# Shared experts of a two-layer kernel: gate and up products as three float32r products of split operands

## The chip, the cores and the metric

The kernel runs on one core of a Trainium2 chip. The metric is the device time of one execution in microseconds (us); the median of several executions counts. The engines are TensorE (PE; its weight loads are listed as PEld), VectorE (DVE), ScalarE (ACT), GpSimd (POOL) and SyncE (SP), which here only issues transfers.

## The reference, cut to what matters

Two layers over 2048 tokens of width 256. Each layer adds an attention over 1601 context rows and a feed-forward part to the tokens. The feed-forward part of the first layer is a mixture of experts: 16 routed experts, two per token, and two shared experts that see every token.

```python
flat = x.reshape(-1, Dx)                       # layer-normed tokens, 2048 x 256
logits = flat @ gate_w                         # 16 experts, two chosen per token, capacity 320
...
def _swiglu(x, w1, w3, w2):
    return jax.nn.silu(x @ w1) * (x @ w3) @ w2
shared = jax.vmap(lambda w1, w3, w2: _swiglu(flat, w1, w3, w2))(sw1, sw3, sw2)
out = out + shared.mean(0)                     # sw1, sw3: 2 x 256 x 512; sw2: 2 x 512 x 256
```

## The kernel before

The program is a sequence of stages, each a block with one hand-written instruction list per engine, tied by semaphores. `build` calls them in order: attention of layer 0 (0 to 655 us), `route_and_share` (655 to 862), `run_experts`, `combine_and_attend` and `feed_forward`. Only `route_and_share` is touched.

*Head.* VectorE normalises the tokens in four groups of four tiles of 128 (`Norm.on_vector`: statistics of group g, then the normalisation of group g − 1). TensorE turns each group so that the width lies on the partitions: eight turns f, two for each group, into the four PSUM halves of `gu` (lines 1044 to 1052). A turn f of 4 or more waits until half f − 4 has been copied (`t_free`). ScalarE copies each half to `tokT` (line 1136) and raises `t_free`. After all eight, TensorE forms the routing logits, `gate_w` against `tokT` in float32 (lines 1056 to 1060), in four column groups of the array.

*Units.* The shared experts run as 32 units: four blocks of 512 tokens, in each two experts times four slices of 128 hidden columns. A unit n is two pairs of float32 products of 128x128 by 128x512 (`sw1` and `sw3`, two width chunks each, line 1078) into one of two `gu` buffers. ScalarE takes the SiLU of the first half (line 1146), VectorE multiplies it with the second into `hidden` (line 1170, "unit's product"), and unit n + 2 waits for that (`h_done`). After unit 1 of the next block, "down" products of a block (line 1092) are added to the tokens by VectorE (line 1175). The list `EVENTS` fixes this order: units 0 to 7, units 8 and 9, down 0, units 10 to 17, down 1, units 18 to 25, down 2, units 26 to 31, down 3.

*Routing beside the units.* After unit 0, TensorE turns the logits (line 1106). VectorE then runs gating steps, a few per unit (`finish_gates`, `best_gate` twice, `order_keys`, `lay_keys`), between the units' products. After unit 6 TensorE turns the keys (line 1112). From unit 7 on a binary search for each expert's capacity limit runs in 32 rounds, 16 for the high half of the key and 16 for the low: VectorE counts (line 1236), TensorE sums the counts with one product of one column (line 1068), VectorE takes the next step (lines 1246 and 1247). A round follows each half unit, or each half tile of a down product. Between rounds 15 and 16 VectorE rewrites the keys (`lower_keys`). After down 1 come the slots (`place`), after unit 19 the addresses (`address`), and at the nine events after that, nine steps that prepare the next layer's ternary weights (`NextLayer.on_vector`). With the addresses GpSimd scatters token rows to `slots_in` by 32 indirect transfers (line 1037).

*Transfers.* SyncE issues the gate weights, six loads of shared weights (512 KB each), the constants, four zero fills of `slots_in` (1280 KB each, from a zeroed tile) and then the next layer's loads, all on one queue.

## Time and profile before

| | us |
|---|---|
| median of 3 executions | 1369.22 (1366.15 to 1372.34) |
| profiled execution, its own time | 1372.92 |
| its span | 1371.1 |
| TensorE busy | 1254.0 (91%) |
| VectorE busy | 822.5 (60%) |
| ScalarE busy | 692.7 (51%) |
| GpSimd busy | 117.9 (9%) |

The page of the profile gives shares over all stages, and the chain that ended last reaches back only through the last stage, so neither tells what a change in `route_and_share` is worth. That is read from stretches of time, the timeline and what the idle time before an instruction ended with (in square brackets). Matmuls overlap in the pipeline: the distance between starts is the cost of one in a stream, its own duration is longer. A float32 product appears as two records. PEclk is the TensorE clock granted, 1.00 being 2.4 GHz and 0.50 being 1.2 GHz.

### The profile page before, as it was taken

To read this page: it belongs to the slowest core of one execution; us is meant where nothing else is said; L and a number is where in the kernel's file an instruction comes from. 1 tells how busy PE (TensorE), PEld (TensorE's weight loads), DVE (VectorE), ACT (ScalarE), POOL (GpSimd) and SP (SyncE) were. 2 spreads that over 40 slices of the span, in tenths; PEclk is the share of its full clock that TensorE was granted. 3 is DMA by queue.
4 is the path that set the end of the run, shared out by engine and by line. 5 is a ranking of instruction groups with operands and counts; after the bars stand their busy time and mean duration, and the time that the engine had idled before them with its cause. 6 is when DMAs were issued, how large, how long until landed. Compare 5 with 4: busy or idle time off the path is not lost. (4 is left out here: it accounts for less than half of the span.)

```text
span 1371.1 us, 21365 instructions
## 1 busy us (share of the span) xinstructions
PE 1254.0 (91%) x8155; PEld 704.5 (51%) x8156; DVE 822.5 (60%) x1701; ACT 692.7 (51%) x949; POOL 117.9 (9%) x127
## 2 busy tenths in 40 slices
PE   6979999999999999999699999799999977999646
PEld 3534444444444444443355655577777755788415
DVE  4867999999999999990565542111111145322597
ACT  4326777777777777779310011122222214455495
POOL 3300000000000000000000073000000054000200
PEclk9887999999999999999799999899999997999879
DMA  6490000000000000000810021445445244000001
GB/s 202 82 201 29 13 13 13 13 14 13 14 14 13 13 13 14 2 1 2 313 66 1 0 81 43 159 136 172 164 136 172 90 72 62 1 0 1 20 0 62
DMA packets 55887, 83.36 MB, mean 61 GB/s; under 512 B 8829, under 2 KB 35453, under 8 KB 55294
## 3 DMA queue, kind: packets, MB, share of 16 engines
q1 hardware_dynamic: 51660, 73.05, 17.4%
q0 software_dynamic: 3072, 8.39, 3.2%
q8 instruction: 56, 0.92, 0.3%
q10 hardware_dynamic: 1074, 0.79, 0.2%
q14 instruction: 25, 0.20, 0.1%
HBM read 57.23 MB, written 24.25 MB: 59 GB/s over the span
## 5 line engine op out<-in xcount | busy, mean ns | idle before, releaser
L749 DVE TENSOR_REDUCE max_part<-ring 128x1 f32<-128x512 f32 x768 | 479.0, 684 | 41.8 <-PE ring L503 40.0
L714 ACT ACTIVATE probs<-scores 128x1024 f32<-128x1024 f32 (+1 forms) x416 | 421.2, 1026 | 105.0 <-PE scores L535 95.2
L535 PE MATMUL scores<-q_aug,k_aug 52*128 52x512 f32 (+1 forms) x832 | 291.5, 459 | 8.9 <-DVE parts L729 8.0
L503 PE MATMUL ring<-k_aug,q_aug 50*128 50x512 f32 x768 | 282.9, 457 | 3.6 <-DVE k_aug L743 1.9
L549 PE MATMUL acc<-probs,values 128*32 128x256 f32 (+1 forms) x3328 | 267.5, 394 | 2.4 <-ACT acc_sb L702 0.4
L503 PEld LDWEIGHTS ring<-k_aug,q_aug 50*128 50x128 f32 x768 | 120.2, 188 | 166.8 <-DVE max_part L749 126.1
L1552 DVE TENSOR_TENSOR ehidden<-esilu,egu 128x320 f32<-128x320 f32 x64 | 31.2, 488 | 205.6 <-ACT esilu L1515 205.6
L1456 PE MATMUL egu<-slot_rowsT,ew 128*128 128x320 f32 x512 | 143.1, 438 | 2.6 <-DMA ew<-in_ew 2.6
L549 PEld LDWEIGHTS acc<-probs,values 128*32 128x32 f32 (+1 forms) x3328 | 66.5, 108 | 133.2 <-issue 82.9
L535 PEld LDWEIGHTS scores<-q_aug,k_aug 52*128 52x128 f32 (+1 forms) x832 | 116.5, 183 | 27.7 <-ACT probs L714 13.3
L1078 PE MATMUL gu<-tokT,sw_sb 128*128 128x512 f32 x256 | 119.4, 611 | 4.4 <-DVE hidden L1170 4.3
L1456 PEld LDWEIGHTS egu<-slot_rowsT,ew 128*128 128x128 f32 x512 | 97.7, 192 | 44.7 <-issue 6.9
L1845 PE MATMUL o_bank<-v,z 128*128 128x256 f32 (+1 forms) x416 | 105.6, 381 | 0.0
L1146 ACT ACTIVATE silu<-gu 128x512 f32<-128x512 f32 x32 | 19.0, 597 | 145.1 <-PE gu L1078 141.4
L1515 ACT ACTIVATE esilu<-egu 128x320 f32<-128x320 f32 x64 | 28.0, 437 | 116.7 <-PE egu L1456 116.7
L1078 PEld LDWEIGHTS gu<-tokT,sw_sb 128*128 128x128 f32 x256 | 47.2, 195 | 56.6 <-issue 48.6
L1845 PEld LDWEIGHTS o_bank<-v,z 128*128 128x128 f32 (+1 forms) x416 | 72.9, 191 | 6.3
L1467 PE MATMUL ey_bank<-ew,ehidden 128*128 128x256 f32 x256 | 59.5, 385 | 3.6 <-DVE ehidden L1552 2.6
L434 POOL TENSOR_TENSOR x_tok<-x_tok,head_out 128x256 f32<-128x256 f32 x16 | 11.8, 735 | 582.1 <-DVE head_out L783 582.1
L1092 PE MATMUL y_bank<-sw_sb,hidden 128*128 128x256 f32 x256 | 58.5, 383 | 2.4 <-DVE hidden L1170 1.4
L1774 POOL DMA_INDIRECT got<-slots_out,fetch x32 | 33.6, 1051 | 280.9 <-SPq L1719 271.5
L1467 PEld LDWEIGHTS ey_bank<-ew,ehidden 128*128 128x128 f32 x256 | 47.3, 190 | 11.9 <-issue 4.4
(252 smaller groups left out, 1234.7 us busy)
## 6 DMA issues: line engine op xcount, KB each, us to landing
ew<-in_ew SPq DMA_DIRECT2D x48, 512.0 KB, 4.7
q_aug<-q_parts SPq DMA_DIRECT2D x90, 64.0 KB, 2.3
slots_in<-zeros SPq DMA_DIRECT2D x4, 1280.0 KB, 15.2
q_parts<-parts SPq DMA_DIRECT2D x8, 512.0 KB, 12.6
slot_rows<-slots_in SPq DMA_DIRECT2D x32, 128.0 KB, 4.1
slots_out<-y_sb SPq DMA_DIRECT2D x32, 128.0 KB, 1.8
k_aug<-k_parts SPq DMA_DIRECT2D x18, 200.1 KB, 8.2
k_parts<-parts SPq DMA_DIRECT2D x6, 512.0 KB, 5.7
```

What stands on the lines that cost most here:

```text
L503: last = pe.matmul(b[:, :], q_aug[at:at + ROWS_MASKED, slot, pair, qt * P:(qt + 1) * P], k_aug[at:at + ROWS_MASKED, HG // 2 * g + pair, k ...
L535: last = pe.matmul(scores[pair][0:rows, par, :], k_aug[at:at + ROWS_ALL, HG // 2 * g + pair, t * P:t * P + rows], q_aug[at:at + ROWS_ALL, ...
L549: last = pe.matmul(acc[HEAD_PE * h:HEAD_PE * (h + 1), cols], values[0:rows, g, t, h, :], probs[slot][0:rows, h, cols], start=(t == 0 and h ...
L714: act.activation(probs[slot][0:rows, 2 * pair:2 * pair + 2, :], scores[pair][0:rows, :, :], ACT.Exp, scale=SCORE_SCALE).then_inc(score_fre ...
L749: dve.tensor_reduce(part[:, qt, 2 * pair + par, k:k + 1], b[:, :], AX.X, ALU.max).then_inc(ring_free, 1)
L1078: last = pe.matmul(gu[n % 2][:, j, :], w[:, s, c, f * P:(f + 1) * P], tokT[:, c, blk * BANK:(blk + 1) * BANK], start=(c == 0), stop=(c == ...
L1092: last = pe.matmul(y_bank[tt % 2][:, 0:D], hidden[blk % 2][:, u, tt * P:(tt + 1) * P], sw2[:, s, f, :], start=(u == 0), stop=(u == UB - 1))
L1456: last = pe.matmul(gu[f % 2][:, j, 0:CAP], w[i][:, c, f * P:(f + 1) * P], rowsT[i][:, c, :], start=(c == 0), stop=(c == DC - 1))
L1467: last = pe.matmul(y_bank[t][:, 0:D], hidden[i][:, f, t * P:(t + 1) * P], w2[i][:, f, :], start=(f == 0), stop=(f == FC - 1))
L1552: dve.tensor_tensor(hidden[i][:, f, :], silu[f % 2][:, :], gu[f % 2][:, 1, 0:CAP], ALU.mult).then_inc(h_done, 1)
L1774: pool.indirect_dma_start(out=got[k][:, t, :], out_offset=None, in_=slots_out_dram[:, :], in_offset=bass.IndirectOffsetOnAxis(ap=route["fe ...
L1845: last = pe.matmul(o_bank[tt][:, 0:D], z[i][0:rows, t, tt * P:(tt + 1) * P], v[0:rows, t, :], start=(t == 0), stop=(t == KT - 1))
```

## The change

The tokens and the gate and up weights of the shared experts are each held as two float32r parts: a high part, rounded by a copy on ScalarE, and a low part, the difference. A float32 product becomes three float32r products into the same accumulator: high times high, high weight times low token, low weight times high token.

- ScalarE's copy of a turned half writes `tok_hi` and raises `tok_rounded`; VectorE subtracts (`take_low`) into `tok_lo` and raises `t_free`. The subtraction for group 0 stands before the statistics of the last group, those for groups 1 to 3 after the last normalisation.
- The routing logits stay float32 and take both parts, twice the products.
- The weights are loaded into `hidden[1]` (unused until block 1), rounded by ScalarE (`round_weights`; expert 0 before the logits' copy, expert 1 after it) and subtracted by VectorE (expert 0) and GpSimd (expert 1) in `split_weight`. TensorE waits for the parts of an expert in block 0 only; VectorE waits for all before it first writes `hidden[1]`.
- The loads of `sw2` move behind those of `sw1` and `sw3`. The zeroed tile shrinks from 2560 to 128 columns a partition and is read 20 times by each zero fill.

```diff
--- before.py
+++ after.py
@@ -924,16 +924,18 @@
         m = Memory(nc, scope)
         ident = keep["ident"]
         norm = Norm(m, "ln2", normed)
-        tokT = m.sb("tokT", [P, DC, N])
-        sw1, sw3 = (m.sb(n, [P, SHARED, DC, F]) for n in ("sw1_sb", "sw3_sb"))
+        tok_hi, tok_lo = (m.sb(n, [P, DC, N], F32R) for n in ("tok_hi", "tok_lo"))
+        sw_lo = [m.sb(n, [P, SHARED, DC, F], F32R) for n in ("sw1_sb", "sw3_sb")]
+        sw_hi = [m.sb(n, [P, SHARED, DC, F], F32R) for n in ("sw1_hi", "sw3_hi")]
         sw2 = m.sb("sw2_sb", [P, SHARED, FC, D])
 
         gate_w, gate_b = m.sb("gate_w_sb", [P, DC, GATE_PE]), m.sb("gate_b_rows", [P, E])
         logitsT = m.sb("logitsT", [P, BANK])
         const = m.sb("const", [P, C_ALL])
-        zeros = m.sb("zeros", [P, 2560])
+        zeros = m.sb("zeros", [P, D // 2])
         silu = [m.sb(f"silu{i}", [P, BANK]) for i in range(2)]
         hidden = [m.sb(f"hidden{i}", [P, SHARED * FC, BANK]) for i in range(2)]
+        sw_raw = [[hidden[1][:, DC * (2 * s + w):DC * (2 * s + w + 1), :] for s in range(SHARED)] for w in range(2)]
         gu = [m.ps(f"gu{i}", [P, 2, BANK]) for i in range(2)]
         y_bank = [m.ps(f"y_bank{i}", [P, BANK]) for i in range(2)]
         small = m.ps("small", [P, BANK])
@@ -958,7 +960,8 @@
 
         sh_in, gate_in, const_in = m.sem("sh_in"), m.sem("gate_in"), m.sem("const_in")
         zero_set, zero_out = m.sem("zero_set"), m.sem("zero_out")
-        t_full, t_free = m.sem("t_full"), m.sem("t_free")
+        t_full, tok_rounded, t_free = m.sem("t_full"), m.sem("tok_rounded"), m.sem("t_free")
+        SW_AT = DC * NORM_GROUPS
         gate_zero, gated, gated_copied = m.sem("gate_zero"), m.sem("gated"), m.sem("gated_copied")
         logits_ready, shifted, expd = m.sem("logits_ready"), m.sem("shifted"), m.sem("expd")
         gu_ready, silu_done, h_done = m.sem("gu_ready"), m.sem("silu_done"), m.sem("h_done")
@@ -1005,21 +1008,27 @@
 
         block = scope.enter_context(nc.Block())
 
+        def split_weight(engine, s, w):
+            low, high, raw = (x.rearrange("p c f -> p (c f)") for x in (sw_lo[w][:, s], sw_hi[w][:, s], sw_raw[w][s]))
+            engine.tensor_tensor(low, raw, high.bitcast(F32), ALU.subtract).then_inc(t_free, 1)
+
         @block.sync
         def _(sp):
             sp.wait_ge(gate_zero, 1)
             sp.dma_start(gate_w[:, :, 0:E], a["gate_w"].rearrange("(c p) e -> p c e", p=P)).then_inc(gate_in, 16)
             sp.dma_start(gate_b[:, :], a["gate_b"].partition_broadcast(P)).then_inc(gate_in, 16)
             for s in range(SHARED):
-                sp.dma_start(sw1[:, s], a["sw1"][s].rearrange("(c p) f -> p c f", p=P)).then_inc(sh_in, 16)
-                sp.dma_start(sw3[:, s], a["sw3"][s].rearrange("(c p) f -> p c f", p=P)).then_inc(sh_in, 16)
+                for w, name in zip(sw_raw, ("sw1", "sw3")):
+                    sp.dma_start(w[s], a[name][s].rearrange("(c p) f -> p c f", p=P)).then_inc(sh_in, 16)
+            for s in range(SHARED):
                 sp.dma_start(sw2[:, s], a["sw2"][s].rearrange("(c p) f -> p c f", p=P)).then_inc(sh_in, 16)
             sp.dma_start(const[:, :], a["const"]).then_inc(const_in, 16)
 
             sp.wait_ge(zero_set, 1)
             for i in range(SLOTS * D // (P * 2560)):
                 r = P * 2560 // D
-                sp.dma_start(slots_in_dram[i * r:(i + 1) * r, :].rearrange("(p k) d -> p (k d)", p=P), zeros[:, :]
+                sp.dma_start(slots_in_dram[i * r:(i + 1) * r, :].rearrange("(p k) (a n) -> p (k a) n", p=P, a=2),
+                             zeros[:, :].rearrange("p (o n) -> p o n", o=1).broadcast_to([P, 2 * r // P, D // 2])
                              ).then_inc(zero_out, 16)
             layer.load(sp, a)
             sp.wait_ge(zero_out, 16 * (SLOTS * D // (P * 2560)))
@@ -1029,6 +1038,10 @@
             pool.memset(gate_w[:, :, :], 0.0).then_inc(gate_zero, 1)
             pool.wait_ge(gate_zero, 1)
             pool.memset(zeros[:, :], 0.0).then_inc(zero_set, 1)
+            pool.wait_ge(t_free, SW_AT + 2)
+            for w in range(2):
+                pool.wait_ge(tok_rounded, SW_AT + 2 + w + 1)
+                split_weight(pool, 1, w)
             pool.wait_ge(zero_out, 16 * (SLOTS * D // (P * 2560)))
             pool.wait_ge(idx_ready, TOP)
             pool.wait_ge(norm.norm_done, NT)
@@ -1054,11 +1067,13 @@
             pe.wait_ge(gate_in, 32)
 
             for c in range(DC):
-                for j in range(BLOCKS):
-                    last = pe.matmul(small[GATE_PE * j:GATE_PE * (j + 1), :], gate_w[:, c, :], tokT[:, c, j * BANK:(j + 1) * BANK],
-                                     start=(c == 0), stop=(c == DC - 1), tile_position=(0, GATE_PE * j))
+                for part in (tok_hi, tok_lo):
+                    for j in range(BLOCKS):
+                        last = pe.matmul(small[GATE_PE * j:GATE_PE * (j + 1), :], gate_w[:, c, :],
+                                         part[:, c, j * BANK:(j + 1) * BANK].bitcast(F32),
+                                         start=(c == 0 and part is tok_hi), stop=(c == DC - 1 and part is tok_lo),
+                                         tile_position=(0, GATE_PE * j))
             last.then_inc(gated, 1)
-            pe.wait_ge(sh_in, 16 * 3 * SHARED)
             pe.wait_ge(const_in, 16)
 
             def search_round(n):
@@ -1073,10 +1088,14 @@
                 s, f = divmod(u, FC)
                 if n >= 2:
                     pe.wait_ge(h_done, n - 1)
-                for j, w in enumerate((sw1, sw3)):
-                    for c in range(DC):
+                for j in range(2):
+                    if blk == 0 and f == 0:
+                        pe.wait_ge(tok_rounded, SW_AT + 2 * s + j + 1)
+                        pe.wait_ge(t_free, SW_AT + 2 * s + j + 1)
+                    products = [(w[j], tok, c) for c in range(DC) for w, tok in ((sw_hi, tok_hi), (sw_hi, tok_lo), (sw_lo, tok_hi))]
+                    for i, (w, tok, c) in enumerate(products):
                         last = pe.matmul(gu[n % 2][:, j, :], w[:, s, c, f * P:(f + 1) * P],
-                                         tokT[:, c, blk * BANK:(blk + 1) * BANK], start=(c == 0), stop=(c == DC - 1))
+                                         tok[:, c, blk * BANK:(blk + 1) * BANK], start=(i == 0), stop=(i == len(products) - 1))
                     if j == 1:
                         last.then_inc(gu_ready, 1)
                     search_round(first_round + j)
@@ -1133,10 +1152,19 @@
                 if c == 0 and g + 1 < NORM_GROUPS:
                     norm.on_scalar(act, g + 1)
                 act.wait_ge(t_full, f + 1)
-                act.activation(tokT[:, c, g * BANK:(g + 1) * BANK], gu[f % 4 // 2][:, f % 2, :], ACT.Copy
-                               ).then_inc(t_free, 1)
+                act.activation(tok_hi[:, c, g * BANK:(g + 1) * BANK], gu[f % 4 // 2][:, f % 2, :], ACT.Copy
+                               ).then_inc(tok_rounded, 1)
+
+            def round_weights(s):
+                act.wait_ge(sh_in, 16 * 3 * SHARED)
+                for w in range(2):
+                    act.activation(sw_hi[w][:, s].rearrange("p c f -> p (c f)"),
+                                   sw_raw[w][s].rearrange("p c f -> p (c f)"), ACT.Copy).then_inc(tok_rounded, 1)
+
+            round_weights(0)
             act.wait_ge(gated, 1)
             act.activation(logitsT[:, :], small[:, :], ACT.Copy).then_inc(gated_copied, 1)
+            round_weights(1)
             act.wait_ge(shifted, 1)
             act.activation(gates[:, :, :], work[:, :, :], ACT.Exp).then_inc(expd, 1)
             for n in range(UB * BLOCKS):
@@ -1164,6 +1192,9 @@
 
             def unit(n):
                 dve.wait_ge(silu_done, n + 1)
+                if n == UB:
+
+                    dve.wait_ge(t_free, SW_AT + 2 * SHARED)
                 if n >= 2 * UB:
 
                     dve.wait_ge(y_ready, 4 * (n // UB - 1))
@@ -1304,7 +1335,19 @@
                     dve.tensor_tensor(route["send"][k][:, :], col[:, :], dummy, ALU.add).then_inc(idx_ready, 1)
                     dve.wait_ge(idx_ready, k + 1)
 
-            norm.on_vector(dve, x_tok)
+            def take_low(g):
+                for f in range(DC * g, DC * (g + 1)):
+                    dve.wait_ge(tok_rounded, f + 1)
+                    cols = slice(g * BANK, (g + 1) * BANK)
+                    dve.tensor_tensor(tok_lo[:, f % DC, cols], gu[f % 4 // 2][:, f % 2, :], tok_hi[:, f % DC, cols].bitcast(F32),
+                                      ALU.subtract).then_inc(t_free, 1)
+
+            norm.on_vector(dve, x_tok, before=lambda g: take_low(0) if g == NORM_GROUPS - 1 else None)
+            for g in range(1, NORM_GROUPS):
+                take_low(g)
+            for w in range(2):
+                dve.wait_ge(tok_rounded, SW_AT + w + 1)
+                split_weight(dve, 0, w)
             dve.wait_ge(gate_in, 32)
             dve.wait_ge(const_in, 16)
             shift_logits()
```

## Rows read from the trace of the kernel before

**Rows 1.** Busy time in stretches: stretch, length, busy (x instructions) by engine, granted clock, DMA.
```profile
670.63:674.20 3.57, 3.57 (x16) 0.59 (x16) 0.00 (x0) 0.00 (x0) 0.00 (x0) 0.50 1.02 430
...
778.72:797.32 18.60, 16.08 (x39) 6.96 (x38) 14.48 (x33) 1.82 (x4) 4.08 (x4) 0.91 0.06 22
797.32:847.12 49.80, 48.39 (x147) 27.26 (x146) 16.59 (x23) 6.54 (x11) 31.36 (x28) 1.00 0.22 77
```
**Rows 2.** Groups by line: operation, shapes, count, busy us and mean ns, idle before.
```profile
L1078 PE MATMUL gu<-tokT,sw_sb 128*128 128x512 f32 x256 | 119.4, 611 | 4.4 <-DVE hidden L1170 4.3
```
**Rows 3.** Timeline, ScalarE, units near the end: start us, us, engine, line, operation.
```profile
838.88 0.60 ACT L1146 ACTIVATE silu<-gu 128x512 f32<-128x512 f32 x1 [2.84 <-PE gu L1078]
842.31 0.60 ACT L1146 ACTIVATE silu<-gu 128x512 f32<-128x512 f32 x1 [2.84 <-PE gu L1078]
```
**Rows 4.** Timeline, TensorE: products of float32r operands in the attention stage.
```profile
20.29 0.39 PE L487 MATMUL scores<-parts,sel_q 128*128 128x512 f32 x1
20.52 0.40 PE L487 MATMUL scores<-parts,sel_k 128*128 128x512 f32 x1
```
**Rows 5.** Timeline, TensorE and VectorE: search rounds beside half units.
```profile
737.29 0.38 PE L1068 MATMUL small<-cnt,const 128*128 128x1 f32 x2 [1.48 <-DVE r L1236]
...
739.33 0.28 PE L1068 MATMUL small<-cnt,const 128*128 128x1 f32 x2
...
741.27 0.28 PE L1068 MATMUL small<-cnt,const 128*128 128x1 f32 x2
...
739.65 0.16 DVE L1246 TENSOR_SCALAR inc<-small 128x1 f32<-128x1 f32 x1 [1.03 <-PE small L1068]
...
740.44 0.68 DVE L1170 TENSOR_TENSOR hidden<-silu,gu 128x512 f32<-128x512 f32 x1
```
**Rows 6.** Timeline, head of the stage up to the turned keys.
```profile
666.34 1.38 DVE L899 TENSOR_SCALAR ln_normed<-x_tok,ln_meanvar,ln_rstd 128x256 f32<-128x256 f32 x4
...
669.98 0.60 ACT L1136 ACTIVATE tokT<-gu 128x512 f32<-128x512 f32 x1 [0.26 <-PE gu L1051]
670.63 3.64 PE L1058 MATMUL small<-tokT,gate_w_sb 128*32 128x512 f32 x16 [0.69 <-ACT tokT L1136]
...
678.47 0.60 PE L1106 MATMUL small<-ident,logitsT 128*128 128x128 f32 x4
...
694.01 0.69 DVE L1170 TENSOR_TENSOR hidden<-silu,gu 128x512 f32<-128x512 f32 x1
...
702.20 0.38 PE L1112 MATMUL wide<-ident,hi_tok 128*128 128x128 f32 x2
```
**Rows 7.** Durations of like operations, by line: min/median/max ns, or busy us and mean.
```profile
L1170 DVE TENSOR_TENSOR hidden<-silu,gu x32: 671/686/689, 683.0 to 846.4; 128x512 f32<-128x512 f32 x32
...
L681 ACT ACTIVATE q_aug<-scores x3: 592/592/592, 20.7 to 25.2; 48x512 fp32r<-48x512 f32 x3
...
L2146 ACT ACTIVATE squares<-h 128x1024 f32 (+1 forms) x16 | 16.6, 1040 | 0.0
...
L427 POOL TENSOR_TENSOR x_tok<-x_tok,bv_rows 128x256 f32<-128x256 f32 x16 | 11.0, 722 | 31.1 <-DVE probs L899 31.1
...
L1707 DVE TENSOR_SCALAR ff_w<-ff_w,w_scale x2: 1276/1278/1280, 802.3 to 825.5; 128x2048 f32<-128x2048 f32 x2
```
**Rows 8.** Timeline, TensorE: unit 21 after the hole.
```profile
792.00 5.26 PE L1078 MATMUL gu<-tokT,sw_sb 128*128 128x512 f32 x8 [2.52 <-DVE hidden L1170]
```
**Rows 9.** Transfers: shared weights with their landing times, zero fill, the last scatter.
```profile
L1016 SPq DMA_DIRECT2D sw_sb<-in_sw x2: 468/468/469, 657.4 to 659.3; - x2
...
DMA to landing us min/median/max: 4.4/7.0/9.4
...
slots_in<-zeros SPq DMA_DIRECT2D x4, 1280.0 KB, 15.2
...
836.09 0.96 POOL L1037 DMA_INDIRECT slots_in<-ln_normed,send  x1 [0.30 <-issue]
```

## The prediction, made before the changed kernel was run

> **What bounds the kernel now.** The change touches one stage of one core's program, so I read the stage first, by the view of busy time in stretches [rows 1]. TensorE is busy nearly throughout, 48.39 of 49.80 us in the last long stretch before 847.12; only that from 778.72 to 797.32 has a real hole (16.08 of 18.60). What fills it is line 1078, the gate and up products: 256 records, so two for each of the 128 float32 products [rows 2]. With nothing in the way one unit (four products, eight records) ends every 842.31 − 838.88 = 3.43 us, seen at the SiLU that waits for it [rows 3]. A record thus takes 0.429 us and a float32 product of 512 columns 0.858 us.
>
> What is *not* TensorE's there shows in the timeline. In the search rounds one half unit and one tiny count product alternate every 741.27 − 739.33 = 1.94 us, and VectorE waits 1.03 us for TensorE in a round [rows 5]; TensorE sets the pace. Elsewhere VectorE does: TensorE waits 1.48 us for the count of round 16 [rows 5], 2.52 us for unit 19's product [rows 8], and in units 1 to 6 it follows the gating steps. Time taken off TensorE is worth something only outside those.
>
> **The new products.** Each of the four products of a unit becomes three float32r products over the same 512 columns. The trace has such products: line 487 multiplies float32r operands of 128x128 by 128x512, one record each, and in a stream two of them start at 20.29 and 20.52, 0.23 us apart [rows 4]. Bounds: half a float32 record, 0.215, if those 0.23 hold an overhead that a longer stream hides; and a whole one, 0.43, if the new products should not go in one pass. I take 0.23, the same shape and type. A unit is 12 x 0.23 = 2.76 us instead of 3.43: 0.67 less, a half unit 1.38, 0.34 less. If it all counted, 32 x 0.67 = 21 us.
>
> The Trainium skill, page "TensorE: Matmul & The Clock Gate", section "Back-to-back issue gap", gives some 0.13 us per product of 512 columns for a stream of pairs of weight load and product. The 0.23 us of [rows 4], such a stream, contradict it, so the row stands. By that figure a unit would take 12 x 0.13 = 1.6 us, an estimate from the page, and the twelve whole units that count below would give some 14 us more.
>
> **The head of the stage.** ScalarE's copy out of PSUM now writes the high part and VectorE subtracts it for the low part: 8 more subtractions of 128x512, 0.69 us each as line 1170's product (same shape, one operand in PSUM) [rows 7]. The rounding itself costs ScalarE nothing new: a copy that writes float32r takes 592 ns [rows 7]. But the PSUM halves and TensorE's way to the gate are now freed by VectorE. The first two subtractions stand before the last statistics and push the last normalisation (666.34 [rows 6]) back 1.3 us; the next two come after it, the last turns wait for them, and the last two follow the last copies. Stepping through the queues with 0.69 us a subtraction and 0.60 a copy: last normalisation ends at 669.0, third pair of turns copied by 670.1, the last two turns copied at 671.3 and 672.2, last subtraction at 672.9. Before, the last copy ended at 669.98 + 0.60 = 670.6 and the gate began at 670.63 [rows 6]. So the gate begins 2.3 us later.
>
> The gate itself is doubled (high and low part, both as float32): 32 records for 16. Before, 16 took 3.64 us [rows 6] at a granted clock of 0.50, that is 1.2 GHz [rows 1]; gate and unit 0 together took 678.47 − 670.63 = 7.84 us [rows 6]. At 2.4 GHz they would have taken half of 3.43 plus 3.43 = 5.15, so the low level cost 2.7. After: 3.43 + 2.76 + 2.7 = 8.9 us, 1.1 more. The logits are turned 2.3 + 1.1 = 3.4 us later, near 681.9. Bounds: without the low level 0.7, with all of the gate in it (6.86 + 2.76) 4.1.
>
> Weights: four roundings on ScalarE of 128x1024 (1.04 us as line 2146), two subtractions on VectorE (at most 2 x 1.37) and two on GpSimd, at most four times line 427's 0.72 us each [rows 7]. The loads they need were issued by 659.3 and landed in 9.4 us at most, 668.7 [rows 9]; expert 0's parts are then ready by 676, while the gate should run until 679, so they are hidden. Queued behind ScalarE's new wait are the copy of the logits (needed after unit 0) and the exponential. The second expert's roundings delay the exponential only if they end after the logits are shifted: they end near 682, the shift near 683. GpSimd ends by 687, and unit 4 needs it near 695. If the loads came 4 us later, each further us would cost one.
>
> The zero fill now reads a short row many times; its writes fall from runs of 10 KB to 512 B. Four transfers landed in 15.2 us each (median) around 662 to 681 [rows 9]; even five times that ends before 760, and their first user, the scatter, starts after 780. SyncE's later loads queue behind them, the first used near 783. I cost this at nothing.
>
> **From the turned logits to the search.** Before: 678.47 to 702.20, 23.7 us [rows 6]. VectorE's gating steps and the products between them stay; unit 5 may start when the product begun at 694.01 is done, 16.2 us after the turned logits [rows 6]; then units 5 and 6 need 2 x 2.76. That is 16.2 + 5.5 = 21.7, 2.0 less. The search starts 3.4 − 2.0 = 1.4 us later than before.
>
> **The search and after.** Of 32 rounds 22 stand beside half units. Two of these save nothing: round 0 waits for the first count, and round 16 for the step between the key halves (the stall grows from 1.48 by what the half unit lost). VectorE allows the rest: from the start of a round to its end it needs 741.12 − 739.65 = 1.47 us with a unit's product in it [rows 5], against 1.38 + 0.22 = 1.60 on TensorE (0.22 is 1.94 less four records). So 20 x 0.34 = 6.8 us. The down products (the other ten rounds) are unchanged. Units 18 and 19: 2 x 0.67 = 1.3. Units 20 and 21 end at VectorE's address and weight-sum steps: 0. Units 22 to 31: 10 x 0.67 = 6.7; a unit's SiLU and product (0.60 + 0.69) overlap the next unit, and VectorE's product and 1.28 us step of the next layer [rows 7], 1.97 together, fit in 2.76. The scatter on GpSimd issued last at 836.09 [rows 9], 25 us before the stage's end, and moves forward by 6.7 with its addresses; the stage's end moves 12, so it still ends some 20 us ahead.
>
> **The clock.** After the hole of 2.52 us the eight records of unit 21 took 5.26 us instead of 3.43 [rows 8], in a stretch with granted clock 0.91 [rows 1]; the 1.48 us stall left no such mark. Shorter units widen holes: round 16's to 1.8, those of units 2 and 3 to 1.6 or so, unit 21's to 3.2. Unit 21's is hidden by the weight sums. For the others I add 1 us (bounds 0 and 5).
>
> **Sum.** 1.4 − 6.8 − 1.3 − 6.7 + 1.0 = −12.4 us. The profiled execution took 1372.92 us (span 1371.1, 1.8 around it) and would take 1360.5; it lay 3.7 above the median of the runs, 1369.22. On the median: 1356.8, say 1357. With 0.215 us a product the same sum gives −16.9, 1352.
>
> **Rivals.**
> *The clock falls repeatedly*, in units 1 to 4 and after round 16: 4 more, 1361. For: [rows 8]; each fall doubles a unit of 2.76. Against: the 1.48 us stall without a mark. 0.12.
> *VectorE paces the search.* If a round with a product really takes VectorE 1.9 us, the 6.8 are lost: 1364. For: 1.47 is not far from 1.60. Against: VectorE idles in every round now [rows 5]. 0.06.
> *Bigger gain:* the gating steps hide less than I read and all 32 units count: 21 − 3.4 = 18, so 1351, or 1348 without the low level. 0.08.
> *Slower:* a float32r product takes 0.43 us, as a float32 record does. Then a unit is 5.16; it decides from 3.43/12 = 0.286 us. Twenty halves cost 0.86 each, twelve units 1.73 each, so 17 + 21, with the head some 45 us: 1414. Against: line 487 [rows 4]. 0.03.
> *The change does nothing:* the doubled gate and the splits on the path eat a gain that the rows overstate, 1366 to 1371. 0.03.
>
> **Numbers.** Forecast 0.68, own range 1352 to 1362. Leaving out the slower rival, the idle one and the ends, the range is 1349 to 1364. About 0.5% (7 us) is what a measurement of this kernel can tell from no change. Faster: the forecast but for its upper end, clock and bigger gain, 0.86; same, with VectorE's rival, 0.10; slower 0.04.
>
> **What would show it.** Right: SiLUs 2.76 us apart at the end of the stage; rounds 1.6 us apart; logits turned 3 us later, keys 1 to 2 us; the stage 12 to 13 us shorter, nothing else moved. Wrong: a wait for weights in front of unit 0 or unit 4; rounds bound by VectorE; a granted clock of 0.50 inside units 1 to 8; float32r records more than 0.24 us apart, or less than 0.22.

## The result, and the profile after

The changed kernel takes 1363.24 us (median of 11 executions, 1359.41 to 1387.58) against 1372.23 for the kernel before (11, 1366.15 to 1375.98); the ratio is 0.994, 95% interval 0.992 to 0.996. That is 8.1 us less, with an interval of 5.4 to 10.8; the medians alone lie 9.0 apart. A second series gave 0.993 (0.991 to 0.995), 9.3 us. Forecast were 12.4 us less. The direction was right, and most of the mechanism; the size was too large, and one term that was put at nothing is not nothing.

The first profiled execution of the changed kernel (1387.58 us, span 1385.8) was disturbed in the attention stage, ahead of the change, and is left out of the ratio. I therefore compare offsets from the first instruction of the changed stage, VectorE's memset of `ln_eps`, and show the rows of a second execution (span 1360.6, its own time 1362.41). Its timeline, start us and duration, with that memset of the kernel before ahead of it; these answer to [rows 6]:

```profile
655.34 0.06 DVE L904 MEMSET ln_eps<- 128x1 f32 x1 [1.20 <-PEq L101]
...
654.98 0.06 DVE L904 MEMSET ln_eps<- 128x1 f32 x1 [1.20 <-PEq L101]
...
672.65 1.93 PE L1072 MATMUL small<-tok_hi,gate_w_sb 128*32 128x512 f32 x8 [1.41 <-DVE tok_lo L1342]
...
679.41 4.74 POOL L1013 TENSOR_TENSOR sw_sb<-hidden,sw_hi 128x1024 fp32r<-128x1024 f32 x2 [24.09 <-ACT sw_hi L1161]
...
680.42 0.60 PE L1125 MATMUL small<-ident,logitsT 128*128 128x128 f32 x4
...
681.61 0.42 DVE L1213 TENSOR_REDUCE col<-logits 128x16 f32<-128x256 f32 x1
682.07 2.36 DVE L1214 TENSOR_TENSOR work<-logits,col 128x256 f32<-128x256 f32 x1
...
686.89 0.69 DVE L1201 TENSOR_TENSOR hidden<-silu,gu 128x512 f32<-128x512 f32 x1 [0.36 <-ACT silu L1174]
...
704.26 0.38 PE L1131 MATMUL wide<-ident,hi_tok 128*128 128x128 f32 x2
```

The gate begins at +17.67 (672.65 − 654.98) where it began at +15.29: TensorE now waits for VectorE's last low part. And one row is odd: the subtraction at line 1214, which takes the row maxima off the logits, takes 2.36 us for 256 columns. It begins just behind the start of GpSimd's second weight subtraction (681.8) and ends at 684.43, just behind its end (679.41 + 4.74 = 684.15; the row holds both). In the kernel before the same step took 0.42:

```profile
680.12 0.42 DVE L1183 TENSOR_TENSOR work<-logits,col 128x256 f32<-128x256 f32 x1
```

Two search rounds and the last units, which answer to [rows 5] and [rows 3], and the group that answers to [rows 2] (name, count, busy us and mean ns, idle before):

```profile
738.75 0.28 PE L1083 MATMUL small<-cnt,const 128*128 128x1 f32 x2
738.89 0.48 PE L1097 MATMUL gu<-tok_hi,sw_hi 128*128 128x512 f32 x1
739.20 0.40 PE L1097 MATMUL gu<-tok_lo,sw_hi 128*128 128x512 f32 x1
739.44 0.39 PE L1097 MATMUL gu<-tok_hi,sw_sb 128*128 128x512 f32 x1
739.67 0.40 PE L1097 MATMUL gu<-tok_hi,sw_hi 128*128 128x512 f32 x1
...
740.36 0.28 PE L1083 MATMUL small<-cnt,const 128*128 128x1 f32 x2
...
831.58 0.60 ACT L1174 ACTIVATE silu<-gu 128x512 f32<-128x512 f32 x1 [2.12 <-PE gu L1097]
834.30 0.60 ACT L1174 ACTIVATE silu<-gu 128x512 f32<-128x512 f32 x1 [2.12 <-PE gu L1097]
...
L1097 PE MATMUL gu<-tok_hi,sw_hi 128*128 128x512 f32 x128 | 54.5, 426 | 7.6 <-DVE hidden L1201 7.6
```

Products start 0.23 us apart, rounds 1.61 (before 1.94), units end 2.72 apart (before 3.43). The stage as a whole, in us from its start, where "turned" means turned on TensorE, "sum of sizes" is TensorE's product that adds up the next layer's weight sizes, between units 21 and 22, and "last addition" is VectorE's last addition of a down product. The second profiles of each kernel differ from the first, and why is the matter of the experiments:

| | before | before, 2nd | after, 1st | after, 2nd |
|---|---|---|---|---|
| gate begins | 15.29 | 14.99 | 17.67 | 17.67 |
| logits turned | 23.13 | 20.38 | 27.05 | 25.44 |
| first gated product (`hidden`, unit 0) | 27.66 | 24.91 | 33.53 | 31.90 |
| count product of round 0 | 49.08 | 46.32 | 53.13 | 51.50 |
| of round 16 | 81.95 | 79.19 | 83.67 | 82.05 |
| of round 31 | 111.17 | 108.42 | 110.13 | 106.95 |
| addresses turned | 130.33 | 127.58 | 127.90 | 124.69 |
| sum of sizes | 141.76 | 138.97 | 139.32 | 136.11 |
| last SiLU | 190.41 | 187.64 | 182.51 | 179.32 |
| last addition | 205.90 | 203.13 | 198.00 | 194.81 |
| from there to the end | 509.84 | 510.46 | 510.86 | 510.81 |

### The profile page after: what moved, and what is told of

Its sections match the earlier page's. It is cut to its first block and busy times, and to the rows that moved or that the text cites. A ratio compares the mean times of both kernels' runs of the same rounds, so it can differ in the third digit from the quotient of the medians.

```text
span 1385.8 us, 21674 instructions
## 1 busy us (share of the span) xinstructions
PE 1259.9 (91%) x8299; PEld 737.1 (53%) x8300; DVE 832.7 (60%) x1711; ACT 696.6 (50%) x953; POOL 120.3 (9%) x129
## 5 line engine op out<-in xcount | busy, mean ns | idle before, releaser
L535 PE MATMUL scores<-q_aug,k_aug 52*128 52x512 f32 (+1 forms) x832 | 303.1, 474 | 9.4 <-DVE parts L729 8.4
L503 PE MATMUL ring<-k_aug,q_aug 50*128 50x512 f32 x768 | 292.6, 470 | 4.4 <-DVE max_part L749 2.3
L549 PE MATMUL acc<-probs,values 128*32 128x256 f32 (+1 forms) x3328 | 277.8, 408 | 2.2 <-ACT acc_sb L702 0.4
L503 PEld LDWEIGHTS ring<-k_aug,q_aug 50*128 50x128 f32 x768 | 123.9, 194 | 174.9 <-DVE max_part L749 136.5
L535 PEld LDWEIGHTS scores<-q_aug,k_aug 52*128 52x128 f32 (+1 forms) x832 | 121.1, 190 | 28.6 <-ACT probs L714 13.3
L1097 PE MATMUL gu<-tok_hi,sw_hi 128*128 128x512 f32 x128 | 55.0, 430 | 7.9 <-DVE hidden L1201 7.9
L1111 PEld LDWEIGHTS y_bank<-sw_sb,hidden 128*128 128x128 f32 x256 | 47.6, 190 | 9.2 <-DVE hidden L1201 1.8
```

The lines of the kernel that those rows point to most:

```text
L503: last = pe.matmul(b[:, :], q_aug[at:at + ROWS_MASKED, slot, pair, qt * P:(qt + 1) * P], k_aug[at:at + ROWS_MASKED, HG // 2 * g + pair, k ...
L535: last = pe.matmul(scores[pair][0:rows, par, :], k_aug[at:at + ROWS_ALL, HG // 2 * g + pair, t * P:t * P + rows], q_aug[at:at + ROWS_ALL, ...
L549: last = pe.matmul(acc[HEAD_PE * h:HEAD_PE * (h + 1), cols], values[0:rows, g, t, h, :], probs[slot][0:rows, h, cols], start=(t == 0 and h ...
L1097: last = pe.matmul(gu[n % 2][:, j, :], w[:, s, c, f * P:(f + 1) * P], tok[:, c, blk * BANK:(blk + 1) * BANK], start=(i == 0), stop=(i == l ...
L1111: last = pe.matmul(y_bank[tt % 2][:, 0:D], hidden[blk % 2][:, u, tt * P:(tt + 1) * P], sw2[:, s, f, :], start=(u == 0), stop=(u == UB - 1))
```

## The experiments

Two theories of what is missing. Theory A: the sum of the prediction holds, but VectorE is held behind GpSimd's subtractions (1.95 us), and the granted clock moves the rest from execution to execution. Theory B: the products or the rounds gain less than the rows of before promise.

**The changed kernel again.** No edit.

> The changed kernel as it is, once more, for a profile whose attention stage is not disturbed. All offsets are from VectorE's first instruction of the stage (the ln_eps memset) in one profile. First theory (the differences are of the kernel, not of the run): the first gated product of VectorE at +33.5, keys turned at +50.9, round 16 at +83.7 with 2.97 us between rounds 17 and 18, last addition at +198.0, each within 0.3; subtraction L1214 takes 2.37 us again. Second theory (the clock's falls and the held subtraction are accidents of that one profile): L1214 0.42 us, rounds 17 to 18 1.6 apart, keys near +49, last addition near +194.6. What follows the stage: if the +1.0 us after the stage belongs to the change, the end lies 6.9 us nearer the stage's start than in the kernel before; if it is run to run, 7.9 or more.

Line 1214 took 2.36 us again, so the held subtraction belongs to the kernel. Rounds 17 and 18 were 1.61 apart this time, and the last addition came at +194.81, not +198.0. In the first profile TensorE had fallen to the lower level (granted clock 0.51, the lower of its two, 1.2 GHz) after it had waited 1.82 us for round 16's count. Stretches of that first profile (length, busy by engine, granted clock, DMA):

```profile
758.50:762.50 4.00, 2.18 (x11) 1.61 (x10) 3.13 (x12) 0.00 (x0) 0.00 (x0) 0.94 0.00 0
762.50:765.50 3.00, 3.00 (x11) 2.44 (x9) 1.40 (x5) 0.60 (x1) 0.00 (x0) 0.51 0.00 0
765.50:768.50 3.00, 3.00 (x17) 2.52 (x16) 1.85 (x9) 0.60 (x1) 0.00 (x0) 1.00 0.02 5
```

Eleven TensorE instructions in the middle stretch, seventeen in the next: that fall cost 1.56 us (rounds 16 to 30 took 24.51 us, and 22.95 in the second profile). So each theory of this run was half right. What follows the stage is not shorter or longer by the change: 510.81 and 510.86, and from 508.4 to 512.1 over all thirteen profiles of this study.

**The second expert's weights rounded earlier.**

```diff
             round_weights(0)
+            round_weights(1)
             act.wait_ge(gated, 1)
...
-            round_weights(1)
             act.wait_ge(shifted, 1)
```

> ScalarE rounds the second shared expert's weights right behind the first's, ahead of its wait for the gate, so GpSimd's two subtractions run some 4 us earlier, while VectorE waits for the logits. First theory (a subtraction of two SBUF operands on VectorE is held while one on GpSimd runs): L1214 falls from 2.37 us to 0.42, the first gated product comes at +31.6 instead of +33.5, keys turned at +48.9 to +49.0 instead of +50.9, last addition at about +196.0 instead of +198.0, the whole 1.9 us shorter. Second theory (L1214 was slow for another reason, such as the transfers that run then or the operand col it has just got): L1214 stays at 2.4 and the last addition at +198.0. Third (the held time is only moved): another VectorE step is longer by 2 us and keys stay at +50.9.

GpSimd and VectorE's two steps on the logits:

```profile
680.51 4.72 POOL L1013 TENSOR_TENSOR sw_sb<-hidden,sw_hi 128x1024 fp32r<-128x1024 f32 x2 [19.98 <-DVE sw_sb L1013]
...
687.57 0.42 DVE L1213 TENSOR_REDUCE col<-logits 128x16 f32<-128x256 f32 x1
688.03 0.43 DVE L1214 TENSOR_TENSOR work<-logits,col 128x256 f32<-128x256 f32 x1
```

GpSimd is done at 685.23, and line 1214 takes 0.43 us. From the turned logits to the first gated product: 6.48 and 6.46 us in the two profiles of the changed kernel, 4.53 here, as in both of the kernel before. The keys were turned at +48.08, and the last addition came at +191.98, 2.83 us earlier than the +194.81 of the second profile. (The numbers that I expected start from the first profile.) Of these 2.83, the hold gives 1.93 and unit 22, which ran at the higher level here, 1.6; the logits, turned 0.74 later, take 0.74 of it back. The whole was 0.994 of the kernel before (0.989 to 0.999): a single series can't show 2 us; the rows do.

**GpSimd's work in eight pieces.**

```diff
-            engine.tensor_tensor(low, raw, high.bitcast(F32), ALU.subtract).then_inc(t_free, 1)
+            pieces = 4 if s == 1 else 1
+            n = DC * F // pieces
+            for i in range(pieces):
+                part = slice(i * n, (i + 1) * n)
+                last = engine.tensor_tensor(low[:, part], raw[:, part], high[:, part].bitcast(F32), ALU.subtract)
...
+            last.then_inc(t_free, 1)
```

> GpSimd's two subtractions of the second expert's weights cut into four pieces each (eight of about 0.6 us in place of two of 2.39), at the same place in the order. If VectorE's two-operand steps are shut out for as long as one GpSimd instruction holds the path, L1214 waits for the rest of one piece only: 0.42 to about 1.1 us in place of 2.37, and the later two-operand steps that meet further pieces wait up to 0.6 each; the first gated product at +32.1 to +33.5. If the two share the path in turns, element by element, L1214 stays near 2.4 us whatever the pieces. If L1214 was slow for another reason: 2.37 as well, and then early_round does not shorten it either.

Here GpSimd is at work through VectorE's steps all the same:

```profile
698.23 6.21 POOL L1018 TENSOR_TENSOR sw_sb<-hidden,sw_hi 128x256 fp32r<-128x256 f32 x8 [22.73 <-ACT sw_hi L1169]
...
700.92 0.42 DVE L1222 TENSOR_TENSOR work<-logits,col 128x256 f32<-128x256 f32 x1
...
702.57 0.43 DVE L1228 TENSOR_TENSOR gates<-gates,col 128x256 f32<-128x256 f32 x1
703.03 0.83 DVE L1229 TENSOR_TENSOR gates<-gates,gate_b_rows 128x256 f32<-128x256 f32 x1
```

The step that took 2.36 us takes 0.42, another 0.83 in place of 0.42, and GpSimd's eight take 6.21 instead of 4.74. Part of that is the price of more instructions (undisturbed ones follow each other after 0.70 us, eight of them 5.6); for the rest they wait in turn: the three pieces that meet these three steps take 0.93, 0.97 and 0.90 us, the others 0.73 to 0.74. Logits to first gated product: 4.61. A path that is shared element by element is ruled out; one instruction has it at a time, to its end. The whole was 0.995 of before (0.992 to 0.999), which again can't show 2 us.

The run with two products (below) shows the same without any edit there. Its logits come earlier, while GpSimd is still in the first of its two subtractions:

```profile
679.31 4.88 POOL L1013 TENSOR_TENSOR sw_sb<-hidden,sw_hi 128x1024 fp32r<-128x1024 f32 x2 [22.71 <-ACT sw_hi L1161]
...
681.07 0.92 DVE L1214 TENSOR_TENSOR work<-logits,col 128x256 f32<-128x256 f32 x1
...
683.21 1.26 DVE L1220 TENSOR_TENSOR gates<-gates,col 128x256 f32<-128x256 f32 x1
```

The first subtraction takes 2.40 us and ends at 681.71; line 1214 ends 0.28 us behind it and is done, while the second then holds line 1220 to 1.26 us.

**Filled holes.** Seven idle products before round 16's wait and seven before the sum of sizes:

```diff
+                    if first_round + j == KEY_BITS:
+                        pe.wait_ge(y_done, BANK // P)
+                        fill(7)
                     search_round(first_round + j)
...
                 if event == TERNARY_AT[1]:
+                    pe.wait_ge(y_done, 2 * BANK // P)
+                    fill(7)
                     layer.sum_sizes(pe, small)
```

> Seven products of the shared weights into an idle bank, which nobody reads, just ahead of the two waits of TensorE in which its granted clock was seen to fall behind: before count product 16 (idle 1.82 us) and before the sum of sizes in unit 21 (idle 2.06 us). Nothing of the result is left out. First theory (TensorE falls to the lower clock behind a hole, and that is what rounds 17 and unit 22 pay): rounds 17 to 18 1.61 apart in place of 2.97, unit 22 2.76 in place of 3.7, last addition 2.3 us earlier, +195.7 in place of +198.0. Second theory (the clock falls from time to time whatever TensorE does): rounds 17 to 18 and unit 22 as before, or a fall elsewhere, last addition +198 or, if the fill itself is late, up to 0.5 later.

```profile
733.11 1.75 PE L1081 MATMUL y_bank<-tok_hi,sw_hi 128*128 128x512 f32 x7
735.09 0.38 PE L1087 MATMUL small<-cnt,const 128*128 128x1 f32 x2 [0.24 <-DVE r L1276]
...
784.50:789.40 4.90, 4.90 (x13) 3.74 (x13) 4.63 (x3) 0.00 (x0) 3.88 (x4) 0.50 0.23 82
```

(The last row is a stretch.) There is no fall behind the filled hole of round 16. The second filled hole tells nothing, because in this execution the clock fell one unit earlier, in unit 21, behind another hole (3.22 us, for VectorE's product), and was up again when unit 22 began. The sum of sizes came 2.1 us further behind the addresses than in the other profiles; 1.9 of these are the seven idle products, which ran behind the slowed unit from 789.39 to 791.25. The last addition came at +193.69, the whole was 0.994 of before (0.991 to 0.996). That is neither theory: the falls seen stand behind holes, but which hole is followed by one changes from execution to execution. Of eight profiles of the changed kernel's products with round 16's hole open, two show the fall there (1.56 us). All eight show one near the sum of sizes. In four it lies in unit 22, behind the sum, and counts (sum of sizes to SiLU 22: 4.87 us, against 3.26 to 3.29 in the others). In the other four it lies in unit 21, where the wait for the weight sums hides it: the addresses to the sum of sizes take 11.4 us in all eight. A stretch of each kind, unit 22 in the second profile of after and unit 21 in the run with the early rounding:

```profile
791.50:794.80 3.30, 3.30 (x9) 2.53 (x10) 0.37 (x3) 0.00 (x0) 2.69 (x3) 0.50 0.34 119
...
791.32:794.51 3.19, 3.19 (x8) 1.97 (x6) 3.19 (x3) 0.00 (x0) 2.28 (x4) 0.50 0.24 85
```

In the three profiles with the products of before, round 16's hole, at 1.48 us, was never followed by one.

**The kernel before again.**

> The kernel before, once more, for a second profile of its stage: how far its own offsets (from VectorE's first instruction of the stage) move from execution to execution. First theory (the falls and rises of the granted clock, which moved the changed kernel's stage by 3.2 us between two profiles, +198.0 and +194.8, are in the kernel before as well): gate and unit 0 together between 6.1 and 8.5 us (3.6 before at the high level for unit 0 and 1.8 to 3.6 for the gate), last addition between +203 and +208. Second theory (the kernel before is steady and only the change made it unsteady): gate to the turned logits 7.84 and last addition +205.9, both within 0.3.

The first theory, and further than I expected: gate to turned logits 5.39 us, under the 6.1 of my bound. Its gate ran at the higher level and took 1.92 us instead of 3.64, and everything behind it came 2.76 earlier. Gate rows, and stretches before and from the gate:

```profile
671.25 1.92 PE L1058 MATMUL small<-tokT,gate_w_sb 128*32 128x512 f32 x16 [0.69 <-ACT tokT L1136]
...
664.26:671.25 6.99, 5.20 (x25) 4.56 (x25) 4.31 (x18) 3.72 (x7) 0.00 (x0) 0.58 1.07 401
671.25:674.65 3.40, 3.40 (x20) 1.25 (x21) 0.00 (x0) 1.39 (x2) 0.00 (x0) 1.00 1.02 431
```

So one profile of before does not say at what level its gate runs, and the gate of [rows 6] was the one at the lower level.

**The gate on the high part alone** (the low part's products of the routing logits are left out).

```diff
-                for part in (tok_hi, tok_lo):
+                for part in (tok_hi,):
...
-                                         start=(c == 0 and part is tok_hi), stop=(c == DC - 1 and part is tok_lo),
+                                         start=(c == 0 and part is tok_hi), stop=(c == DC - 1),
```

> The gate reads only the high part of the tokens (the low part's products are left out, so the routing logits have fewer bits; nothing else is left out): the price of the doubled gate. First theory (the stretch at the low clock ends a certain time after TensorE became busy, so 16 records fewer only move it into unit 0): 16 records less at the high level, 1.7 us off the turned logits, all of it passed on to the gated products and the keys: logits +23.7 against +25.4, keys +47.6 against +49.3 of the undisturbed profile. Second theory (the gate's records all run at the low level, whatever stands behind them): 3.4 us, logits +22.0, keys +45.9. Third (VectorE's steps hide the gate): keys unchanged, +49.3.

Logits turned at +24.43, keys at +47.93: 1.01 and 1.35 less than in the second profile (0.30 of the 1.35 because line 1214 was held for less, 2.05 us in all). So VectorE's steps hide nothing of it: the third theory is out. All 16 records ran at the lower level here, and in that profile the last 16 of 32 did not, so the price at equal levels, and with it the choice between the first two, stays undecided.

**Two products in place of three** (the weights' high times the tokens' low part is left out).

> The product of the weights' high part and the tokens' low part is left out (two products in place of three, the outputs have fewer bits): how near TensorE's rounds already are to VectorE's. A half unit is then 4 x 0.23 + 0.23 = 1.15 us. First theory (a round costs VectorE 1.47 us only where a unit's product stands in it, about 0.91 where none does): two rounds take about 2.4 to 2.5 us in place of 3.22, so the ten pairs before the last round save some 7.5 us, and the whole units at the end 0.92 each, limited where VectorE's next-layer step of 1.28 and product of 0.69 stand (1.97): last addition near +178 to +181 in place of +194.8. Second theory (every round costs VectorE near 1.6, so the three products already run at VectorE's pace): rounds stay at 1.5 to 1.6 apart, last addition no earlier than +185.

```profile
702.73 0.38 PE L1083 MATMUL small<-cnt,const 128*128 128x1 f32 x2 [0.70 <-DVE r L1267]
704.11 0.38 PE L1083 MATMUL small<-cnt,const 128*128 128x1 f32 x2
705.46 0.38 PE L1083 MATMUL small<-cnt,const 128*128 128x1 f32 x2
706.85 0.38 PE L1083 MATMUL small<-cnt,const 128*128 128x1 f32 x2
...
709.58 0.38 PE L1083 MATMUL small<-cnt,const 128*128 128x1 f32 x2
```

TensorE now waits for VectorE's count. Two rounds take 2.73 us (709.58 − 706.85), with three products 3.21: the chain through VectorE allows 1.37 a round, more than the 1.2 I expected and less than TensorE's 1.61. TensorE still sets the pace in the changed kernel, so theory B's VectorE-bound search is out. The last addition came at +177.06, a single execution of the whole took 1345.74.

**Idle products ahead of the gate**, of the identity into a bank that nobody reads, in three kernels: before, after, and after with the early rounding.

```diff
+            def warm(times):
+                for _ in range(times):
+                    pe.matmul(y_bank[0][:, 0:P], ident[:, :], ident[:, :], start=True, stop=True)
...
+                if c == 0:
+                    warm((18, 4, 8, 0)[g])
                 pe.wait_ge(norm.norm_done, 4 * (g + 1))
...
+            warm(4)
             pe.wait_ge(t_free, DC * NT // 4)
```

> The kernel before with the same idle products of the identity in TensorE's holes ahead of the turns and the gate (18, 4, 8, 0 and 4 into a bank that nobody reads), so that its gate too runs at the high clock. First theory (the level in the gate follows from the holes before it, in either kernel): gate to turned logits 5.4 us as in the second profile of before, not 7.84; turned logits near +20.4, last addition near +203; whole 1 to 2.8 us less than the kernel before. Second theory (chance): 5.4 to 7.9.

> The changed kernel with the same idle products, and nothing else: with before_warm it is the change alone with the gate at the high clock on both sides. First theory (the sum of the prediction holds but for the held subtraction): turned logits +3.3 us behind those of before_warm, first gated product 1.95 more than that, rounds 1.61 in place of 1.94, last addition 10.1 us earlier than in before_warm (12.0 less the held 1.95; near +193), wholes 9 to 11 us apart. Second theory (some other cost that the offsets do not show eats the gain after the stage): the stage 10 us shorter but the wholes 8 or less apart.

> early_round (the second expert's weights rounded ahead of ScalarE's wait for the gate) and, besides, products of the identity into an idle bank that nobody reads, in TensorE's holes ahead of the turns and of the gate (18, 4, 8, 0 and 4 of them), so that TensorE does not idle before the gate. Nothing of the result is left out. First theory (the gate's low clock follows from the holes before it): the granted clock is 1.0 through all of the gate, unit 0 begins at +21.1 and the logits are turned at +24.0 in every execution; with the held subtraction gone (4.53 from turned logits to the first gated product) that product comes at +28.5, keys at +45.9, last addition at +189 to +190, the whole near 1357, about 1 to 1.5% under the kernel before. Second theory (the level is a matter of chance in an execution): unit 0 anywhere from +21.1 to +24.2. Third (the idle products themselves delay the turns): the gate begins later than +17.7 by as much as they overrun.

In all three the gate ran at the granted clock 1.0. Gate of before and of after with these products, and the stretch of 3.4 us from the latter's start:

```profile
671.83 1.92 PE L1065 MATMUL small<-tokT,gate_w_sb 128*32 128x512 f32 x16
...
673.24 1.06 PE L1079 MATMUL small<-tok_hi,gate_w_sb 128*32 128x512 f32 x8
...
679.67 0.60 PE L1132 MATMUL small<-ident,logitsT 128*128 128x128 f32 x4
...
673.24:676.64 3.40, 3.40 (x32) 0.94 (x32) 2.36 (x2) 1.11 (x2) 0.00 (x0) 1.00 1.15 344
```

That the gate's level follows from what TensorE does before it is supported by these three and the next: with the idle products it was 1.0 in four of four profiles, without them in four of the nine others. It is not proved: in the profile of after with them the clock was at 0.50 from 669.4 to 672.6 and rose just ahead of the gate. Nor is it worth anything that the whole shows: before with them is 1.0015 of before (0.9986 to 1.0044), where I had expected 1 to 2.8 us less. After with them is 0.9943 (0.9923 to 0.9963). Its median of 1362.36 us against the 1372.33 of before with them is 10.0 apart, as the first theory had it. The stage, however, is only 7.50 us shorter in these two profiles (last addition +202.57 and +195.07), 2.6 less than expected. Of those, 1.56 are a fall behind round 16 in the profile of after. The other 1.1 are turned logits at +4.37 in place of +3.3: the idle products bring the gate of before forward, to +14.35, and not that of after, +17.68, which waits for VectorE's subtractions. With the early rounding as well the last addition came at +191.11, 1 us behind the +189 to +190 that I expected, with a fall in unit 22 that cost 1.6; the whole came at 1358.68, 0.989 (0.987 to 0.992).

**The gate's high parts first**, on top of that:

```diff
-            warm(4)
-            pe.wait_ge(t_free, DC * NT // 4)
+            warm(2)
+            pe.wait_ge(tok_rounded, DC * NT // 4)
...
-            for c in range(DC):
-                for part in (tok_hi, tok_lo):
+            for part in (tok_hi, tok_lo):
+                if part is tok_lo:
+                    pe.wait_ge(t_free, DC * NT // 4)
+                for c in range(DC):
```

> early_warm, and the gate reads the high parts of all tokens first and waits for VectorE's low parts only then (2 idle products ahead of the gate). Nothing is left out. First theory (the +2.3 us by which the gate begins later is VectorE's subtractions, and half of the doubled gate can run beside the last of them): gate at +15.9 to +16.3 in place of +17.2, unit 0 at +19.6 to +20.0 in place of +20.8, turned logits and everything behind 0.9 to 1.2 us earlier, last addition near +190. Second theory (unit 0 or the logits wait for the weights' parts, ready by +20.2): logits less than 0.4 us earlier.

```profile
674.90 1.92 PE L1081 MATMUL small<-tok_hi,gate_w_sb 128*32 128x512 f32 x16 [0.24 <-ACT tok_hi L1164]
676.64 1.90 PE L1081 MATMUL small<-tok_lo,gate_w_sb 128*32 128x512 f32 x16
```

The gate begins at +16.23, unit 0 at +19.80, the logits are turned at +22.67, each 1.0 us earlier than with the early rounding and the idle products alone: the first theory. The whole is 1358.05 us, 0.991 of before (0.988 to 0.994), which can't show 1 us. These last two versions are the fastest of those that compute everything; against the changed kernel itself they were not timed side by side.

## Why the prediction was right in kind and too large in size

The terms of the sum, each as the difference of two offsets. The pair on the right has the gate at the higher level on both sides and no hold (early rounding and idle products against the second profile of before). The first three rows lead up to "search starts"; the sum runs from there down:

| term | forecast | after 2nd − before | without hold, equal clock in the gate |
|---|---|---|---|
| gate begins | +2.3 | +2.38 | +2.24 |
| logits turned | +3.4 | +2.31 | +3.28 |
| turned logits to first gated product | 0 | +1.93 | 0.00 |
| search starts (round 0) | +1.4 | +2.41 | +1.45 |
| rounds 0 to 31 | −6.8 | −6.64 | −6.67 |
| units 18, 19 (to the addresses) | −1.3 | −1.41 | −1.39 |
| units 20, 21 (to the sum of sizes) | 0 | −0.01 | +0.03 |
| units 22 to 31 (to the last SiLU) | −6.7 | −5.45 | −5.45 |
| clock | +1.0 | in the rows above | in the rows above |
| stage | −12.4 | −11.09 | −12.02 |

Of the 6.2 us between the forecast of 1357 and the measured 1363.24, the base holds 3.0 and one term of the sum 1.9; 1.3 are open.

**Right.** The price of a product, 0.23 us, taken from an attention row: the rows of after show it again (739.20 to 739.44). The Trainium skill, page "TensorE: Matmul & The Clock Gate", section "Back-to-back issue gap", has some 0.13 us; these rows contradict it. Right as well were the rounds at 1.61 us with TensorE as their bound; the zero fill at nothing (the first scatter moves with its addresses, −5.62 beside −5.64); the gate 2.3 us later; nothing for units 20 and 21.

**Failed: "so they are hidden".** The step on the weights asked only when their parts would be ready, and they were. What it left out is what the subtractions do to others while they run, though its own schedule had GpSimd at work until 687 and VectorE's shift of the logits near 683. GpSimd's second subtraction holds that shift, line 1214, from 0.42 to 2.36 us, on the path from the logits to the keys: a term put at 0 is +1.93, shown by early_round, by the eight pieces and by the run with two products. The prediction named what was queued behind ScalarE's wait, but not who shares a path to memory with GpSimd. With this term the forecast would have been −10.5. The Trainium skill, page "SBUF — State Buffer", section "Who interferes with whom", has the rule: VectorE and GpSimd share a pair of ports as an exclusive lock, held for a whole instruction, which catches a VectorE operation with two operands in SBUF against a GpSimd operation that reads SBUF. The trace agrees, in the exception too: the reduction ahead of it, with one operand, took 0.42 us while GpSimd was at work.

**Failed: the base.** On its own profiled execution (1372.92) the sum gave 1360.5; the second profiled execution of after took 1362.41. The forecast of 1357 came from setting the sum against a median of three, 1369.22, and calling the profile 3.7 us slow. Later series put the median of before at 1371.9 to 1372.5: the profile was typical and the three were low, by 3.0 us against the 1372.23 of the series that was timed with after.

**Right in size by luck, wrong in place: the clock, "+1.0".** The prediction laid its 1.0 us on round 16 and on units 2 and 3, and put unit 21's fall under the cover of the weight sums. One of its own signs of being wrong came true: a granted clock of 0.50 inside units 1 to 8 stands in all nine profiles with three products, in unit 2 (689.2 to 692.4 in the second profile). That costs nothing that the offsets show: without the hold, turned logits to turned keys take 21.89 us (early rounding and idle products) where 21.7 was forecast. What counts is the fall behind round 16 (1.56 us, in two of eight, 0.4 in the mean) and the one in unit 22 (1.6 us, in four of eight, 0.8 in the mean), which the prediction had covered by the weight sums and which in half of the profiles comes behind them. Together that is 1.2 in place of 1.0. Without their fall, units 22 to 31 save 7.06 (sum of sizes to last SiLU 41.59 us against 48.65) in place of 6.7, since a unit takes 2.72 us and not 2.76. My estimate of the mean stage from these terms is 1.45 + 1.93 − 6.65 − 1.4 − 7.06 + 1.2 = −10.5: the forecast and the hold, and little else. The first profile of after had the lower level nearly to the end of its gate (logits +27.05), which with round 16's fall made its stage only 7.9 us shorter than the first of before.

**Open.** −10.5 for the stage against −8.1 and −9.3 measured lies inside both intervals (5.4 to 10.8, and 6.4 to 12.4). Whether the remaining 1.2 to 2.4 us are more falls of the clock in the timed executions than in the profiled ones, or chance, these runs don't settle. Of the rivals, VectorE pacing the search lies nearest by number, at 1364, but its mechanism is refuted (1.37 against 1.61). Of the falling clock, at 1361, the part behind round 16 was seen, in two profiles of eight; those in unit 2 cost nothing that the offsets show.

## What to carry to other kernels

When work is handed to an idle GpSimd, look at which two-operand VectorE steps run beside it: "ready in time" does not make it free. Put it beside a stretch where VectorE waits, or cut it into short instructions, which here cost GpSimd 6.21 us in place of 4.74. And take the base from many executions: a median of three that was off by 0.2% of the whole was off by a quarter of the forecast effect.

## What the runs showed of the hardware

- Two subtractions of 128x1024 float32 take GpSimd 4.74 us and VectorE 2.36. While one runs on GpSimd, a VectorE operation of two SBUF operands waits for the end of that one, and the profile shows that wait as a longer instruction (2.36 us for 0.42), not as idle time.
- The granted clock ahead of and in the same gate was 0.50 in one execution and 0.58, then 1.00 in another of the same kernel, 2.76 us apart in all that follows.
- Float32r products of 512 columns start 0.23 us apart at the granted clock 1.00 and 0.43 apart at 0.50, in the run with the filled holes:

```profile
784.70 0.63 PE L1101 MATMUL gu<-tok_lo,sw_hi 128*128 128x512 f32 x1
785.12 0.63 PE L1101 MATMUL gu<-tok_hi,sw_sb 128*128 128x512 f32 x1
```
